# The timetable of the token work of a spectral tower kernel, moved a quarter of a tile earlier

## The chip, the cores and the metric

One core of a Trainium2 chip. The time is the device time of the core, in microseconds (us), for one execution; lower is better. The engines are named PE (TensorE), DVE (VectorE), ACT (ScalarE), POOL (GpSimd) and SP (SyncE).

## The reference

The input is 64 images of 64x64 pixels and 3 channels. A tower (`_L0_tok_ref`) makes of each image a 64x64 map: a linear layer to 32 channels with layer norm, then 4 layers, each a spectral convolution (FFT, 24x12 kept modes, each multiplied by its own 32x32 complex matrix, inverse FFT) plus a 1x1 convolution, layer norm and GELU, and at the end a dense head 32 to 128 to 64 to 1 per pixel. Each row of a map is then a token of 64 numbers: there are 64x64 = 4096 tokens. The tokens pass through

```
h = _layernorm(h + _L0_attn_ref(h, ...))   # causal ReLU attention within an image
h = _layernorm(h + _L0_ffn_ref(h, ...))    # product keys, gather of 16 rows for 8 heads, softmax attention
```

In `_L0_ffn_ref` each token finds, for each of 8 heads, the best 16 of 64x64 product keys, gathers 16 rows of a table of keys and values for each head, sums them with softmax weights to one key and one value, and a causal softmax attention within the image runs over these.

## The kernel before

**The tower** runs in 8 rounds (`GROUPS`) of 8 images. A round has four stages of a spectral layer and a fifth, the dense stage. In a stage of a layer the engines pass 25 step slots (16 steps and 9 to drain) and 13 mode slots (`MODE_SLOTS`); the dense stage has 26 slots. So a round has 4 x 38 + 26 = 178 slots. In this text stage 0 is slots 0 to 37, stage 1 is 38 to 75, stage 2 is 76 to 113, stage 3 is 114 to 151, and the dense stage is 152 to 177. PE makes the products, ACT and DVE take them out of PSUM. In the dense stage the steps of the first four images come first and those of the second four come after them. The rows of the maps go to memory (`tower`) in 8 pairs of steps: PE makes a pair in `fc3_step` (L356), DVE moves it (L675), and SP stores it with 8 DMAs (`store_rows`, L194). Pair n is stored in the slot i = 2n + 10 of the dense stage. Rounds 0 and 1 are written out, rounds 2 to 7 are one loop.

**The token work** (class `Ffn`) runs beside the tower, a tile of 128 tokens (two images) at a time, so 4 tiles a round and 32 in all. It has three parts.

- pre, from `hin` to `pick2sum` (`PRE`): load the rows (SP, L1064), first attention and layer norm, product keys, and on DVE the selection of 16 of 64 (`A`, `B`), the joint list (`best`, `index`) and 16 of it (`C`), and nine operations over 128x1600 numbers that pick the indices (L1316, L1319, L1321). The indices are ready with L1324.
- sums: POOL gathers 16 rows for each of 8 heads (L1083, `pool_group`), 128 gathers a tile, into two buffers of a head each (`GB` = 2). ACT scales the 16 rows of a head in four parts (L1193), DVE folds and sums them (`fold`: L1337; `sum`: L1343 twice and L1347). The sum of a head frees its buffer for the head after next, and POOL waits for that (`s_ws`), and at the first head of a tile also for the indices (`s_idx`).
- post, from `h1Tq` to `store` (`POST`): the second attention over the tile, layer norm (`ln2`), and the store of the result (SP, L1069).

**The order** of the token work on each engine is a table made ahead of time. `tile_events` gives each event of a tile a time in units of a tile (a quarter of a round), counted from the tile's own start; `timetable` turns the times into slots. The sums go by the table `TIME` (how long each slot takes), pre and post by the table `ROOM` (how much room a slot has). At the end of each slot every engine carries out the slot's events in order, in its one queue, so an event that has to wait holds up the tower's work behind it on the same engine. A PE event is a job: all jobs share one PSUM bank, so PE waits before each job until ACT or DVE has read the job before. The events of a tile lie up to three tiles behind the tower, so at the end of the last round the token work that is left runs alone. This is the tail (`Ffn.tail`, table `ORDER_T`): the rest of the sums of five tiles, pre of tiles 28 to 31, post of tiles 26 to 31.

The lines that matter: L275 first product of a round; L283, L284, L296, L303, L312 steps; L407 first product of the modes, L425 mix; L336 `fc1`, L344 `fc2`, L356 `fc3`; L1109 `hT`, L1121 `h1T` and `h1Tq`, L1124 `qpk`, L1129 `sim0` and `sim1`, L1133 `qT`, L1137 `kT`; L1151 `o0` and `o1`; L1238, L1240 and L1242 the selections. In the kernel after the change every line from 868 on has a number higher by one.

## Time and profile before

| | us |
|---|---|
| median of 3 runs | 6834.09 (6821.73 to 6841.02) |
| the profiled execution, its own time | 6840.01 |
| its span, first to last instruction | 6838.2 |
| round 0, without token work | 550.8 |
| round 1 | 736.5 |
| rounds 2 to 7 | 788.7, 784.8, 785.1, 785.9, 777.5, 766.9 |
| tail, from the last `fc3` to the end | 846.0 |

A round is counted from its first L275 to the next round's; the last one ends with its last L356. Outside the span the profiled execution has 1.8 us. The granted TensorE clock is 0.768 of full speed on average over the span. Rows of the profile name engine, line and operation; "idle before" is the time that the engine stood still ahead of the row's instruction, with what ended it.

### The profile page before, as it was taken

How to read it: one execution, taken by the hardware profiler on the slowest of the kernel's cores; microseconds unless marked ns; L12 is line 12 of the kernel's file. 1: busy time of each engine (PE TensorE's matmuls, PEld its weight loads, DVE VectorE, ACT ScalarE, POOL GpSimd, SP SyncE). 2: the span in 40 equal slices, each digit the busy share in tenths (PEclk: the TensorE clock that was granted, in tenths of full speed). 3: DMA queues.
4: the chain of work that ended last, by engine and by line, in shares of the span. 5: the costliest groups of instructions: out<-in, count | busy, mean ns of one | idle time of the engine just before them, and what ended most of it. 6: DMA issues, size and time to landing. Idle time of an engine off the chain costs nothing.

```text
span 6838.2 us, 135984 instructions
## 1 busy us (share of the span) xinstructions
PE 4902.8 (72%) x44522; PEld 3841.9 (56%) x44522; DVE 4540.7 (66%) x14790; ACT 4004.9 (59%) x9660; POOL 4131.8 (60%) x4100
## 2 busy tenths in 40 slices
PE   8888877877778787788778877777778777821111
PEld 7865766466646666376655766366655666411111
DVE  5556776677767776678766776678766777644441
ACT  5555665766566665766656665766657665732322
POOL 0000566676656766666766766567666676577775
PEclk9898887887777777878877777978878877855555
DMA  1000121122112221112211221122211222111111
GB/s 40 22 15 18 55 68 51 54 60 60 58 48 61 61 60 56 54 58 60 63 50 51 65 63 57 42 61 71 60 50 54 60 69 60 39 52 52 52 52 42
DMA packets 182079, 362.72 MB, mean 53 GB/s; under 512 B 88000, under 2 KB 90048, under 8 KB 181184
## 3 DMA queue, kind: packets, MB, share of 16 engines
q0 software_dynamic: 131072, 268.70, 13.8%
q1 hardware_dynamic: 50256, 84.79, 3.9%
q8 instruction: 376, 6.16, 0.4%
q14 instruction: 375, 3.07, 0.1%
HBM read 351.10 MB, written 2.10 MB: 52 GB/s over the span
## 4 chain that ended last, share of the span: by engine, by line
PE 39%; DVE 22%; issue 13%; POOL 13%; ACT 10%; SPq 1%; DMA 1%; DVEq 0%; ACTq 0%; POOLq 0%
POOL ffn L1083 13%; PE psum L312 4%; PE psum L437 4%; PE psum L425 3%; PE psum L447 3%; PE psum L296 3%; DVE dk L716 3%; PE psum L283 3%; PE psum L407 3%; PE psum L284 2%; ACT ffn L1193 2%; PE psum L275 2%; PE psum L344 2%; DVE ffn L1240 2%; PE psum L303 2%
## 5 line engine op out<-in xcount | busy, mean ns | idle before, releaser
L1083 POOL DMA_INDIRECT ffn<-in_kv,ffn x4096 | 4131.6, 1009 | 2670.3 <-issue 1947.1
L1193 ACT ACTIVATE ffn<-ffn 128x128 f32<-128x128 f32 x4096 | 1299.5, 393 | 675.3 <-DMA ffn<-in_kv,ffn 672.2
L623 DVE TENSOR_REDUCE ssq<-sq 128x16 f32<-128x512 f32 x640 | 437.2, 683 | 460.1 <-ACT yz L497 428.2
L283 PEld LDWEIGHTS psum<-wconv,h 128*128 128x128 f32 x4096 | 529.9, 200 | 215.2 <-ACT yz L497 117.0
L494 ACT ACTIVATE sq<-psum 128x512 f32<-128x512 f32 x640 | 380.5, 594 | 441.4 <-PE psum L284 281.6
L283 PE MATMUL psum<-wconv,h 128*128 128x128 f32 x4096 | 585.6, 288 | 51.8 <-ACT yz L497 49.6
L1337 DVE TENSOR_TENSOR ffn<-ffn 128x1024 f32<-128x1024 f32 x256 | 313.2, 1224 | 421.0 <-ACT ffn L1193 408.2
L296 PEld LDWEIGHTS psum<-cst,yz 128*128 128x128 f32 x2560 | 315.3, 152 | 475.0 <-issue 246.5
L312 PE MATMUL psum<-cst,pl 128*128 128x96 f32 x4096 | 570.4, 287 | 14.3 <-DVE pl L662 14.3
L296 PE MATMUL psum<-cst,yz 128*128 128x128 f32 x2560 | 442.1, 299 | 181.5 <-DVE yz L654 95.9
L425 PE MATMUL psum<-xg,wm 32*64 32x32 f32 x18432 | 480.2, 273 | 114.2 <-DVE dk L716 61.5
L716 DVE COPY dk<-psum 32x192 f32<-32x192 f32 x768 | 367.0, 478 | 287.2 <-PE psum L425 262.4
L312 PEld LDWEIGHTS psum<-cst,pl 128*128 128x128 f32 x4096 | 541.5, 206 | 19.8 <-issue 12.8
L425 PEld LDWEIGHTS psum<-xg,wm 32*64 32x64 f32 x18432 | 461.6, 200 | 151.7 <-issue 148.6
L284 PE MATMUL psum<-xg,cst 96*128 96x512 f32 x1024 | 539.2, 608 | 0.0
L572 ACT ACTIVATE dk<-psum 32x192 f32<-32x192 f32 x768 | 373.1, 486 | 280.7 <-PE psum L425 253.0
L662 DVE COPY pl<-psum 128x512 f32<-128x512 f32 x512 | 350.0, 686 | 189.3 <-PE psum L312 186.2
L654 DVE TENSOR_TENSOR yz<-yz,rs 128x512 f32<-128x512 f32 x640 | 436.6, 682 | 2.2
L504 ACT ACTIVATE h<-psum,lnc 128x512 f32<-128x512 f32 x512 | 398.4, 778 | 40.0 <-PE psum L296 36.0
L437 PE MATMUL psum<-cst,dk 128*96 128x64 f32 x1536 | 253.7, 368 | 176.2 <-DVE dk L716 139.7
L497 ACT ACTIVATE yz<-psum 128x512 f32<-128x512 f32 x640 | 379.2, 593 | 0.0
L437 PEld LDWEIGHTS psum<-cst,dk 128*96 128x96 f32 x1536 | 248.2, 279 | 182.7 <-issue 173.7
(145 smaller groups left out, 8906.4 us busy)
## 6 DMA issues: line engine op xcount, KB each, us to landing
wm<-in_modes SPq DMA_DIRECT2D x192, 384.0 KB
ffn<-in_kv,ffn POOLq DMA_INDIRECT x4096
tower<-pl SPq DMA_DIRECT2D x512, 2.0 KB
h<-in_x SPq DMA_DIRECT2D x64, 48.0 KB
ffn<-in_consts SPq DMA_DIRECT2D x1, 1497.0 KB, 8.1
ffn<-tower SPq DMA_DIRECT2D x32, 32.0 KB, 1.7
out<-ffn SPq DMA_DIRECT2D x32, 32.0 KB
cst<-in_consts SPq DMA_DIRECT2D x1, 818.0 KB, 4.5
```

The lines of the kernel that those rows point to most:

```text
L283: mm(y[:, j * P:(j + 1) * P], blk, w, start=(j == 0), stop=False, skip_group_check=True)
L284: last = mm(y, fwi[0:96, (r % 2) * P:(r % 2 + 1) * P], gi[0:96, at:at + BANK], start=False, stop=True, skip_group_check=True)
L296: last = nc.tensor.transpose(t_bank[:, j * P:(j + 1) * P], z[:, j * P:(j + 1) * P], ident)
L312: last = mm(a_bank[at % 2][:, j * 96:(j + 1) * 96], p[:, j * P:(j + 1) * P], fw, start=True, stop=True)
L425: last.append(mm(out, wm[rows, w0:w0 + 64], xs[rows, x0:x0 + 32], start=True, stop=True))
L437: last = mm(out[0:96, m * 64:(m + 1) * 64], m2[:, at:at + 96], cbd2, start=True, stop=True)
L504: A(pixel_run(h, i // 8, i), t_bank.rearrange("p (j x) -> p j x", x=P), fn, scale=lnc[:, 0:1], bias=lnc[:, 1:2]).then_inc(s_h, 1)
L623: V.tensor_reduce(ssq[:, b * 64 + (i % 4) * 16:b * 64 + (i % 4 + 1) * 16], sq[:, (i % 2) * BANK:(i % 2 + 1) * BANK].rearrange("p (a c) -> ...
L654: V.tensor_tensor(z, z, r, ALU.mult).then_inc(s_z, 1)
L716: last = V.tensor_copy(mix_dst(m2, n, part), mix_src(src, part))
L1083: self.nc.gpsimd.indirect_dma_start(out=self.gb[:, at:at + 128], out_offset=None, in_=self.d["kv"], in_offset=bass.IndirectOffsetOnAxis(ap ...
L1193: last = A(row, row, ACT.Identity, scale=self.wt[:, n * TOPK + k:n * TOPK + k + 1])
```

## The change

A constant `EARLY` = -0.25 is added to the time of every event of a tile. All the token work moves a quarter of a tile earlier against the tower, that is 1/16 of a round, some 11 slots. Nothing is added to the work or removed from it, and no operation changes.

```diff
--- before.py
+++ after.py
@@ -864,6 +864,7 @@
 GB = 2
 PARTS = 4
 UNIT = 10000
+EARLY = -0.25
 
 TOP = ["max0", "find0", "drop0", "max1", "find1"]
 PRE = (["hT", "qkv", "att", "ctx", "res1", "ln1", "h1T", "qpk", "sim0"] + ["A" + x for x in TOP] + ["sim1"]
@@ -884,15 +885,15 @@
 def tile_events(tile):
 
 
-    start, end = 0.04, 0.88
+    start, end = EARLY + 0.04, EARLY + 0.88
     events = [(start - 0.03, "hin")]
     events += [(start + (end - start) * n / len(PRE), kind) for n, kind in enumerate(PRE)]
-    events += [(0.65, "expw"), (0.69, "norm")]
+    events += [(EARLY + 0.65, "expw"), (EARLY + 0.69, "norm")]
     for u in range(HEADS):
         for p in range(PARTS):
-            events.append((0.97 + (u + (p + 1) / PARTS) / HEADS, "scale%d%d" % (u, p)))
-        events += [(0.99 + (u + 1) / HEADS, "fold%d" % u), (1.0 + (u + 1) / HEADS, "sum%d" % u)]
-    events += [(at, kind) for kind, at in POST]
+            events.append((EARLY + 0.97 + (u + (p + 1) / PARTS) / HEADS, "scale%d%d" % (u, p)))
+        events += [(EARLY + 0.99 + (u + 1) / HEADS, "fold%d" % u), (EARLY + 1.0 + (u + 1) / HEADS, "sum%d" % u)]
+    events += [(EARLY + at, kind) for kind, at in POST]
     return [((tile + TILES) * UNIT + round(at * UNIT), kind, tile) for at, kind in events]
 
 
```

Two things follow in the table. The first tile of a round (tile 0, 4, 8 and so on) now has its `hin` in slot 170 of the round that makes its rows, and eleven of its events, up to `Amax0`, in slots 170 to 177 of the dense stage. And two heads of sums of each tile come to lie before the point in the tower where they were; round 0, which had no token work, now has eleven events.

On **SP**, in round 0, this is how the load of tile 0 lay against the stores of the maps (L194, 8 to a pair) and the loads of the next round (L159, L161). Before:

```order
L167 DMA lnc<-in_ln 128x2
L194 DMA tower<-pl 4x1x128 x32
L159 DMA h<-in_x 12x1024 x4
L161 DMA h<-in_ones 1x4096
L194 DMA tower<-pl 4x1x128 x32
L159 DMA h<-in_x 12x1024 x4
L161 DMA h<-in_ones 1x4096
L167 DMA lnc<-in_ln 128x2
L1064 DMA ffn<-tower 128x64
```

And now, with L1065 for the L1064 of before:

```order
L167 DMA lnc<-in_ln 128x2
L194 DMA tower<-pl 4x1x128 x32
L159 DMA h<-in_x 12x1024 x4
L161 DMA h<-in_ones 1x4096
L194 DMA tower<-pl 4x1x128 x8
L1065 DMA ffn<-tower 128x64
L194 DMA tower<-pl 4x1x128 x24
L159 DMA h<-in_x 12x1024 x4
```

The load stood behind all stores and behind the first load of round 1. It now stands behind the fifth pair of stores (pair 4) and ahead of the last three.

On **PE**, the end of round 0 and the start of round 1 (L275 on) were:

```order
L344 MATMUL psum<-cw,cst 64x512 x4
L356 MATMUL psum<-z2x,cst 32x512 x2
L356 MATMUL psum<-dk,cst 32x512 x2
L275 MATMUL psum<-wx,h 128x128 x12
L1109 MATMUL psum<-cst,ffn 64x128
L275 MATMUL psum<-wx,h 128x128 x8
```

and now are, with L1120 `res1`, L1122 `h1T`, L1125 `qpk`, L1130 `sim0`:

```order
L1120 MATMUL psum<-ffn 128x64
L344 MATMUL psum<-cw,cst 64x512 x4
L1122 MATMUL psum<-cst,ffn 64x128
L356 MATMUL psum<-z2x,cst 32x512 x2
L356 MATMUL psum<-dk,cst 32x512 x2
L1125 MATMUL psum<-ffn 128x128 x4
L1130 MATMUL psum<-ffn 128x256 x2
L275 MATMUL psum<-wx,h 128x128 x28
```

The jobs `qpk` and `sim0` now stand between the last `fc3` and the first product of the next round. In the loop `kT` of an older tile (L1138) stands between the two. Before, the first job was `hT` (L1109), behind three steps of the new round.

On **DVE**, the end of the loop and the start of the tail were:

```order
L1337 TENSOR_TENSOR ffn<-ffn 128x1024
L736 REGISTER_ALU
L736 COMPARE_AND_BRANCH
L1343 TENSOR_TENSOR ffn<-ffn 128x512
L1343 TENSOR_TENSOR ffn<-ffn 128x256
L1347 TENSOR_TENSOR ffn<-ffn 128x2x64
L1254 SCALAR_TENSOR_TENSOR ffn<-psum,ffn 128x128
L1337 TENSOR_TENSOR ffn<-ffn 128x1024
```

and now are, with L1338 `fold`, L1239 the selection `Amax0`, L1344 and L1348 `sum`:

```order
L1338 TENSOR_TENSOR ffn<-ffn 128x1024
L1267 REGISTER_ALU
L1239 MAX ffn<-ffn 128x8 x8
L1212 REGISTER_ALU
L736 REGISTER_ALU
L736 COMPARE_AND_BRANCH
L1344 TENSOR_TENSOR ffn<-ffn 128x512
L1344 TENSOR_TENSOR ffn<-ffn 128x256
L1348 TENSOR_TENSOR ffn<-ffn 128x2x64
```

Before, the first sum of the tail was head 7 of tile 26, with the 40 heads of tiles 27 to 31 behind it. Now it is head 1 of tile 27, with 38 heads behind it.

The events of a round in the loop, before and after, by their slots (tiles of the round are called first to fourth): the indices of the first tile are done in slot 38 and now in 29, of the second in 89 (70), of the third in 134 (119), of the fourth in 173 (163). The scaling of their head 0 begins in slot 45 (34), 91 (80), 139 (125) and slot 0 of the next round (167). The buffer of the second tile's head 0 is free with the sum of head 6 of the tile before it, slot 85 (74). The three jobs `qpk`, `kT`, `sim` in a row stood in slots 16, 103 and 144, and now stand in 176 and 177, 94 and 137. `expa` stood in slots 30, 71, 122 and 165, and now stands in 22, 66, 107 and 152.

## Rows read from the trace of the kernel before

**Rows 1.** Windows by round (columns in the first line), and the tail as the last.
```profile
core 0: us, PE busy (x) PEld busy (x) DVE busy (x) ACT busy (x) POOL busy (x), PEclk, DMA share, GB/s
16.00:566.80 550.80, 498.08 (x5185) 394.39 (x5185) 293.50 (x636) 308.82 (x565) 0.00 (x0) 0.90 0.06 19
566.80:1303.30 736.50, 580.32 (x5436) 452.01 (x5436) 529.55 (x1768) 450.99 (x1037) 392.03 (x393) 0.81 0.17 50
...
2876.80:3661.90 785.10, 618.29 (x5564) 484.19 (x5564) 565.83 (x1848) 499.01 (x1208) 519.47 (x513) 0.79 0.20 57
...
5992.20:6838.20 846.00, 142.51 (x509) 109.37 (x509) 317.62 (x1293) 251.69 (x812) 617.15 (x634) 0.50 0.17 50
```

**Rows 2.** Windows of the gathers alone (L1083): in the tail, and after its last gather.
```profile
5992.20:6802.40 810.20, 617.15 (x634) 0.50 0.18 52
6802.40:6838.20 35.80, 0.00 (x0) 0.50 0.01 3
...
6150.00:6314.20 164.20, 125.30 (x128) 0.50 0.18 52
```

**Rows 3.** Groups of instructions on DVE in the tail: the last addition of each head.
```profile
L1347 DVE TENSOR_TENSOR ffn<-ffn 128x128 f32<-128x128 f32 x41 | 13.2, 323 | 1.4
```

**Rows 4.** Windows of round 0: steps of a mid stage, dense stage.
```profile
126.30:190.50 64.20, 60.65 (x443) 50.58 (x441) 41.40 (x97) 38.80 (x72) 0.00 (x0) 1.00 0.06 20
...
453.60:566.80 113.20, 98.90 (x548) 38.76 (x545) 49.57 (x106) 76.14 (x129) 0.00 (x0) 1.00 0.01 4
```

**Rows 5.** Windows of round 4: steps of stages 0, 1 and 3, dense stage last.
```profile
2876.80:2974.50 97.70, 85.46 (x467) 75.66 (x467) 67.80 (x243) 59.28 (x145) 68.19 (x68) 0.69 0.21 62
...
3045.60:3126.40 80.80, 71.94 (x502) 59.35 (x499) 64.71 (x186) 62.16 (x151) 62.20 (x62) 0.98 0.22 67
...
3344.90:3440.70 95.80, 74.11 (x488) 61.66 (x485) 77.96 (x215) 64.97 (x163) 67.08 (x64) 0.89 0.19 58
...
3515.60:3661.90 146.30, 114.69 (x592) 47.43 (x589) 99.57 (x310) 108.89 (x241) 89.20 (x91) 0.91 0.16 44
```

**Rows 6.** Groups of instructions by line, whole span: part of a selection, a pick operation.
```profile
L1240 DVE FIND_INDEX8 ffn<-ffn 128x8 uint32<-128x64 f32 (+1 forms) x1536 | 295.3, 213 | 0.3
...
L1316 DVE TENSOR_TENSOR ffn<-ffn 128x1600 f32<-128x1600 f32 (+2 forms) x128 | 153.4, 1219 | 0.4
```

**Rows 7.** Timeline of SP in the dense stage of round 4: stores of pair 4.
```profile
3629.92 6.48 SPq L194 DMA_DIRECT2D tower<-pl  x8
```

**Rows 8.** Timeline of PE there: the token job of slot 171.
```profile
3632.98 1.10 PE L1151 MATMUL psum<-ffn 128*128 128x64 f32 x8
```

**Rows 9.** Timeline of the start of round 5: load of tile 20 and the hT that waits.
```profile
3671.62 0.34 SPq L1064 DMA_DIRECT2D ffn<-tower  x1
...
3673.37 0.40 PE L1109 MATMUL psum<-cst,ffn 128*64 128x128 f32 x1 [3.68 <-DMA ffn<-tower]
```

**Rows 10.** Timeline of the turn from round 4 to round 5.
```profile
3661.92 2.07 PE L275 MATMUL psum<-wx,h 32*128 32x128 f32 x8 [4.96 <-issue]
```

**Rows 11.** Timeline of round 4, stage 0, slot 16: three jobs in a row, then the tower.
```profile
2942.66 1.16 PE L1124 MATMUL psum<-ffn 64*128 64x128 f32 x8
...
2946.15 2.04 PE L1129 MATMUL psum<-ffn 128*128 128x256 f32 x4 [0.78 <-ACT ffn L1175]
...
2947.99 1.06 PE L296 MATMUL psum<-cst,yz 128*128 128x128 f32 x4
```

**Rows 12.** Timeline of ACT at the first head of tile 13.
```profile
3251.17 0.99 ACT L1193 ACTIVATE ffn<-ffn 128x128 f32<-128x128 f32 x3 [5.64 <-DMA ffn<-in_kv,ffn]
```

**Rows 13.** Windows of PE around the turn, with its granted clock (after the count).
```profile
3621.00:3658.60 37.60, 30.94 (x181) 1.00 0.17 48
3658.60:3709.80 51.20, 44.20 (x184) 0.50 0.28 81
```

**Rows 14.** Timeline of PE in the dense stage: four L344 behind a wait.
```profile
3598.09 1.98 PE L344 MATMUL psum<-dk,cst 128*64 128x512 f32 x4 [6.27 <-ACT dk L532]
```

**Rows 15.** Timeline of PE there at full clock: four L344.
```profile
3631.97 1.08 PE L344 MATMUL psum<-cw,cst 128*64 128x512 f32 x4
```

## The prediction

> **What bounds the kernel now.** I read the windows by round first [rows 1]. A round without token work takes 550.8 us, the first with token work 736.5, a full one 785.1; then 846.0 us of tail, in which PE works 142.5 us. So four tiles of token work beside the tower cost 785.1 - 550.8 = 234 us, 58.6 a tile, and the same work alone costs more. The gathers alone [rows 2] say why: a tile takes 164.2 us in the tail for 128 gathers, one every 1.28 us without a pause, and POOL ends 810.2 us after the last `fc3`, 35.8 us before the end. The tail goes at the pace of POOL. Its 41 last additions of a head [rows 3] are head 7 of tile 26 and the 40 heads of tiles 27 to 31, at 164.2 / 8 = 20.5 us each.
>
> In a round no engine is full: in [rows 1] PE is busy 618 of 785 us, DVE 566, ACT 499, POOL 519. The stages [rows 4, 5] show what token work does to them: a mid stage's steps take 64.2 us without it (41.4 of DVE) and 80.8, or 95.8, with it (64.7, or 78.0, of DVE); that is 16.6 us for 23.3 of DVE more (0.71) and 31.6 for 36.6 (0.86). A stage's steps pay about 0.8 us for each us of DVE's token work. The dense stage pays 146.3 - 113.2 = 33.1 us for 50.0 (0.66); here all of PE, DVE and ACT rise.
>
> **The change, term by term.** Nothing is added to the work. The shift moves it in three ways.
>
> *1. Out of the tail.* By the table, 39 heads are left where 41 were, and POOL, at work ahead of the sums, has the last five of tile 27 and the 32 of tiles 28 to 31 before it: it has head 2 in its buffer and waits for the sum of head 1. That sum comes after the jobs `qpk`, `kT`, `sim0` and after `Amax0` on DVE. In [rows 11] the three jobs take 2942.66 to 2948.19, 5.5 us; with ACT's read, the fold, eight maxima and the sum I take 11 us after the last `fc3`. So POOL ends at 11 + 37 x 20.5 = 770 us instead of 810.2: **-40 us**. Post of the last tile is the same 35.8. Pre of tiles 28 to 31 lies beside the gathers, as now: DVE is busy 317.6 of 846.0 us in the tail [rows 1].
>
> *2. Into rounds 0 and 1.* A quarter of a tile more, at 58.6 a tile, is 14.6 us. Its pre part is DVE-light (0.8 x 4 us), but it is a chain of waits at the end of round 0: the wait for the load (term 3) and two jobs between the last `fc3` and the next L275, together some 10 us. Round 1 gets two heads of scaling and sums and three jobs of post, 8 us by the difference, and loses its own late `hT`. I take 10 + 8 = **+18 us**; between 8 (only DVE's work counts) and 30 (every wait counts in full).
>
> *3. Within rounds 2 to 7*, the same work at another place, six times:
>
> - The load. SP now has `hin` behind the eight stores of pair 4. In round 4 those run 3629.92 to 3636.40 [rows 7]. At the start of a round the load is issued 0.5 us after SP is free and `hT` runs 1.75 us after the issue (3671.62 to 3673.37) [rows 9], so `hT` would run at 3638.7. PE comes to its job of that slot at 3632.98 [rows 8]. PE waits 5.7 us there, and with it `fc1` and `fc2` behind it in its queue; ACT and DVE have up to a slot of work left, so the wait is worth 3 to 6 us. The wait of 3.68 us at the start [rows 9] goes. Net +1.5. SP's stores of pairs 5 to 7 are behind the load by under 1 us, and nobody waits for them in the dense stage.
> - The three jobs in a row. They held the tower from 2942.66 to 2947.99 in slot 16 [rows 11], 5.3 us. They now stand at the turn, where PE already stood 4.96 us [rows 10] for DVE and the branch. What follows the jobs there is the same branch, so about as much is lost as is saved: 0, between -3 and +1.
> - The indices. The second tile's indices now come four slots before their buffer is free, where they came four after it. ACT's wait of 5.64 us for that tile's first gathers [rows 12], which stood in its queue before the last steps of stage 2, goes. -3, as ACT has some slack; nearest to that row, not to zero.
> - DVE's work by stage. I priced each token event by rows such as [rows 6] (a part of a selection is eight finds of 0.21 us or the like, a pick operation 1.2 us on average) and added them by slot in both tables: steps of stage 0 +15 us, of stage 1 +12, of stage 2 -3, of stage 3 -16; mode slots -14, +1, +7, +17; dense stage -17. In steps that is +8 x 0.8 = +6. In mode slots PE's jobs, which hold up the mix, fall by 4 us, which offsets the +11 of DVE. The dense stage gives back something, but five jobs of post move into slots 160 to 165, where PE has its most tower work. I take -5 for the dense stage and +1 for the modes: +2.
>
> Sum 1.5 + 0 - 3 + 2 = +0.5 a round, **+3 us** for six; bounds of -6 and +7 a round, from these same rows taken at their ends.
>
> **The sum:** -40 + 18 + 3 = -19 us on the profiled execution's 6840.0, 6821. The median of the runs, 6834.1, is 5.9 below it, so 6815 us for the median. A measurement of this kernel can tell about 0.3% from no change, 20.5 us: the forecast lies at that bound, between 6797 and 6833 (three us a round either way), so it is parted between faster and same.
>
> **The clock.** PE ran at 2.4 GHz until 1.6 us behind its last `fc3` of round 4 and then at 1.2 GHz for 51.2 us [rows 13]. In the dense stage a wait of 6.27 us ahead of four L344 [rows 14] has them at 1.98 us where four at full clock take 1.08 [rows 15]. The Trainium skill (TensorE: Matmul & The Clock Gate, Part 1) says that the clock follows how busy PE has been, that idle time throttles it and sustained work releases it. By that rule the new wait speaks against this change: it would cost its stretch twice. This is the first rival.
>
> **The rivals.**
>
> - *A: the wait for the load costs the clock.* Eight rounds, each with a stretch of some 10 us of dense work at 1.2 instead of 2.4 GHz; PE works about two thirds of that time, so +5 us a round, +40 in all: 6855. For it: [rows 14] shows just this behind a wait of like length. Against: that wait was ACT's, and PE in the last dense slots has gaps of 1 us anyway and kept 2.4 GHz for the last 37.6 us [rows 13]. Chance 0.15.
> - *B: the other side. DVE is overloaded in the steps of stages 0 and 1, and the relief elsewhere isn't worth anything.* Its place is the drain slots 16 to 24 of stage 0, in which seven parts of selections, the joint list and the first picks now follow each other. Price: (15 + 12) x 0.8 = +22 a round, less 5 for the modes of stage 0: +17 in place of my +0.5, or +102 for six, 6914. From +3.7 a round the gain of the tail is gone (22 / 6), from +7 the kernel is slower by more than the bound. For it: PE waits for DVE's copies in every drain slot. Against: stage 3, with the most DVE work (78.0) is also the longest, 95.8 us [rows 5], so relief has counted at the same rate. Chance 0.13.
> - *C: the rounds gain.* The index wait goes in full (-5.6), the turn's jobs are hidden in the branch's 4.96 us (-5) and keep PE's clock up over the turn: -5 a round in place of +0.5, -30 for six: 6782. Chance 0.2.
> - *D: the change doesn't do what it says.* The timetable is ahead, but POOL isn't: the tower's last slots outrun the gathers, and the tail begins with as many left. Then only terms 2 and 3 remain: 6855. Against: POOL waits for sums and indices in every round and is busy 519 of 785 us. Chance 0.04.
>
> **How the numbers follow.** The forecast has 0.48, of which 0.24 is faster than the bound and 0.24 same. C adds 0.2 to faster, part of it being less than its full price: 0.19 and 0.01. A gives 0.08 same and 0.07 slower, D 0.03 and 0.01, B 0.01 same and 0.12 slower. Faster 0.43, same 0.37, slower 0.20. The range leaves out most of B (0.1) and the far end of C and A: 6770 to 6862.
>
> **What would show it.** In the profile after: a tail of 39 last additions and 802 to 810 us from the last `fc3`, POOL at 1.28 us a gather in it; a wait of 5 to 6 us before `hT` in the dense stage and none at the start of a round; no gap of 4 us of ACT before the second tile's first scaling; stage 0's and 1's steps longer by some 10 us each, stage 3's shorter by as much; rounds 2 to 6 within 3 us of 785. It is wrong if a full round is longer by 7 us or more (B, or A if the dense stage's matmuls double), or the tail is not shorter by 36 to 46.

## The result

The changed kernel takes 6848.97 us (median of 20 runs, 6827.73 to 6880.37), the kernel before 6834.25 us (20 runs, 6820.44 to 6845.21) on the same chip: a ratio of 1.0027, 95% interval 1.0017 to 1.0037, which is 12 to 25 us slower. The forecast was 6815 us, 19 us faster. The profiled execution took 6848.95 us, its span 6847.1. Windows of the changed kernel follow: rounds 0, 1 and 4, the whole tail, then the tail split at its last gather. The columns are those of [rows 1], which with [rows 2] is what they are set beside:

```profile
16.00:578.30 562.30, 505.83 (x5211) 398.84 (x5211) 296.10 (x651) 310.34 (x571) 0.00 (x0) 0.89 0.06 19
578.30:1333.20 754.90, 598.39 (x5449) 469.87 (x5448) 533.80 (x1777) 459.88 (x1071) 429.67 (x430) 0.79 0.19 52
...
2915.00:3700.10 785.10, 625.18 (x5565) 489.74 (x5565) 565.06 (x1848) 497.76 (x1208) 515.22 (x512) 0.79 0.21 57
...
6049.80:6847.10 797.30, 132.69 (x491) 102.42 (x487) 308.76 (x1270) 240.51 (x776) 577.94 (x598) 0.51 0.19 50
...
6049.80:6810.80 761.00, 118.43 (x435) 90.65 (x431) 299.57 (x1244) 233.18 (x751) 577.90 (x598) 0.51 0.20 52
6810.80:6847.10 36.30, 14.26 (x56) 11.77 (x56) 9.19 (x26) 7.33 (x25) 0.04 (x1) 0.50 0.01 3
```

The tail is 48.7 us shorter: 598 gathers are left where 634 were, and they go at 761.0 / 598 = 1.27 us each. The rounds take all of it and more. Round 0 is 11.5 us longer and round 1 18.4. Rounds 2 to 7 take 4716.7 us together; in two profiles of the kernel before they took 4688.9 and 4698.9, so the change costs 23 us there, and two profiles of one kernel can differ by 10. Stages of round 4 of the changed kernel, steps of stages 0, 1 and 3 and the dense stage, the answer to [rows 5]:

```profile
2915.00:3004.30 89.30, 75.26 (x433) 67.33 (x433) 79.67 (x335) 60.07 (x153) 62.85 (x62) 0.73 0.23 62
...
3067.20:3159.10 91.90, 76.69 (x484) 61.99 (x482) 74.77 (x291) 60.59 (x146) 67.01 (x68) 0.90 0.22 62
3159.10:3228.80 69.70, 51.50 (x766) 47.25 (x767) 49.61 (x136) 37.95 (x100) 38.45 (x40) 0.60 0.21 57
...
3383.40:3477.50 94.10, 79.27 (x501) 65.12 (x499) 66.89 (x158) 62.31 (x151) 72.92 (x70) 0.89 0.23 63
...
3546.70:3700.10 153.40, 121.90 (x622) 53.55 (x620) 86.00 (x186) 111.27 (x249) 96.18 (x95) 0.89 0.17 44
```

DVE's work moved in the direction that was priced, though mostly by less (steps of stage 0 +12 us, of stage 1 +10, of stage 3 -11, dense stage -14, where +15, +12, -16 and -17 were priced). The time did not follow it: stage 0's steps, with 12 us more, are 8.4 shorter; stage 3's, with 11 less, are 1.7 shorter; stage 1's are 11.1 longer; the dense stage, with 14 less, is 7.1 longer. The granted clock of stage 1's steps is 0.90 of full, where [rows 5] has 0.98. The load in the dense stage, timeline of SP, PE and ACT in round 4, beside [rows 7 to 9]:

```profile
3656.10 6.51 SPq L194 DMA_DIRECT2D tower<-pl  x8
3663.05 0.37 SPq L1065 DMA_DIRECT2D ffn<-tower  x1
...
3665.07 0.39 PE L1110 MATMUL psum<-cst,ffn 128*64 128x128 f32 x1 [6.40 <-DMA ffn<-tower]
3665.49 0.27 ACT L1176 ACTIVATE ffn<-psum 64x128 f32<-64x128 f32 x1 [4.82 <-PE psum L1110]
...
3667.54 1.97 PE L344 MATMUL psum<-dk,cst 128*64 128x512 f32 x4
```

```profile
3655.00:3662.10 7.10, 3.67 (x20) 1.00 0.27 68
3662.10:3672.30 10.20, 6.78 (x23) 0.50 0.09 23
```

The second fence is windows of PE alone, the granted clock behind the count. The wait is there (6.40 us), and during it PE falls from 2.4 to 1.2 GHz for 10.2 us. The Trainium skill (TensorE: Matmul & The Clock Gate, Part 1) says that idle time throttles the clock; the trace agrees.

Last, the turn, timeline of PE, beside [rows 10]:

```profile
3691.16 2.07 PE L1125 MATMUL psum<-ffn 64*128 64x128 f32 x8
...
3694.11 1.09 PE L1138 MATMUL psum<-cst,ffn 128*128 128x128 f32 x4 [0.87 <-ACT ffn L1176]
...
3695.97 2.04 PE L1130 MATMUL psum<-ffn 128*128 128x256 f32 x4 [0.78 <-ACT ffn L1176]
...
3700.05 1.22 PE L275 MATMUL psum<-wx,h 32*128 32x128 f32 x4 [2.03 <-issue]
```

From the end of the last `fc3` (3691.2) to the next L275 it is now 8.8 us, where it was 4.96: +3.9. PE is at 1.2 GHz in it (granted clock 0.50 from 3691.2 to 3700.0).

### The profile page after: what moved, and what is told of

The parts are those of the page before. It is cut to its first block, busy times and chain, and to the rows that moved or that the text cites. A ratio compares the mean times of both kernels' runs of the same rounds, so it can differ in the third digit from the quotient of the medians.

```text
span 6847.1 us, 135980 instructions
## 1 busy us (share of the span) xinstructions
PE 4992.7 (73%) x44522; PEld 3918.0 (57%) x44522; DVE 4534.6 (66%) x14790; ACT 3995.2 (58%) x9660; POOL 4094.0 (60%) x4100
## 4 chain that ended last, share of the span: by engine, by line
PE 33%; DVE 25%; POOL 16%; issue 15%; ACT 8%; DMA 1%; SPq 1%; DVEq 1%; ACTq 0%; POOLq 0%
POOL ffn L1084 16%; PE psum L437 4%; PE psum L407 3%; PE psum L312 3%; DVE dk L716 3%; PE psum L425 3%; PE psum L447 2%; DVE ffn L1241 2%; PE psum L283 2%; PE psum L284 2%; PE psum L344 2%; PE psum L296 2%; DVE pl L662 2%; ACT ffn L1194 2%; DVE ffn L1239 2%
## 5 line engine op out<-in xcount | busy, mean ns | idle before, releaser
L1338 DVE TENSOR_TENSOR ffn<-ffn 128x1024 f32<-128x1024 f32 x256 | 312.7, 1221 | 540.5 <-ACT ffn L1194 531.5
L283 PE MATMUL psum<-wconv,h 128*128 128x128 f32 x4096 | 596.2, 291 | 67.9 <-ACT yz L497 67.7
L312 PE MATMUL psum<-cst,pl 128*128 128x96 f32 x4096 | 595.6, 295 | 31.3 <-DVE pl L662 31.3
L312 PEld LDWEIGHTS psum<-cst,pl 128*128 128x128 f32 x4096 | 564.5, 214 | 40.0 <-issue 32.8
L284 PE MATMUL psum<-xg,cst 96*128 96x512 f32 x1024 | 558.3, 628 | 0.0
L662 DVE COPY pl<-psum 128x512 f32<-128x512 f32 x512 | 350.4, 684 | 154.5 <-PE psum L312 141.8
L716 DVE COPY dk<-psum 32x192 f32<-32x192 f32 x768 | 366.8, 478 | 99.3 <-PE psum L425 75.4
L303 PE MATMUL psum<-cst,h 128*128 128x128 f32 x2048 | 340.4, 293 | 32.5 <-DVE pl L662 32.3
L1176 ACT ACTIVATE ffn<-psum 128x512 f32<-128x512 f32 (+1 forms) x352 | 166.9, 474 | 318.2 <-DVE ffn L1272 84.8
```

The costliest lines, as they stand in the source:

```text
L283: mm(y[:, j * P:(j + 1) * P], blk, w, start=(j == 0), stop=False, skip_group_check=True)
L284: last = mm(y, fwi[0:96, (r % 2) * P:(r % 2 + 1) * P], gi[0:96, at:at + BANK], start=False, stop=True, skip_group_check=True)
L312: last = mm(a_bank[at % 2][:, j * 96:(j + 1) * 96], p[:, j * P:(j + 1) * P], fw, start=True, stop=True)
L662: V.tensor_copy(pl[:, (i % 2) * BANK:(i % 2 + 1) * BANK], b_bank[i % 2]).then_inc(s_bD, 1)
L716: last = V.tensor_copy(mix_dst(m2, n, part), mix_src(src, part))
```

## The experiments

Four theories. *1*: the load's wait in the dense stage costs the rounds. *2*: the jobs at the turn do. *3*: the place of DVE's work does (rival B of the prediction, in small). *4*, formed later: ACT's hold at `sim1`, the time that ACT stands at the copy of the scores `sim1` because DVE still reads the buffer. In all, 16 runs. The sums by part, from windows like those above (us; the last column is the ratio to the kernel before on the same chip, with its 95% interval):

| kernel | rounds 0+1 | rounds 2-7 | tail | ratio |
|---|---|---|---|---|
| before, twice | 1287.3; 1286.8 | 4688.9; 4698.9 | 846.0; 845.3 | 1 |
| changed | 1317.2 | 4716.7 | 797.3 | 1.0027 (1.0017 to 1.0037) |
| changed, load earlier | 1311.7 | 4686.1 | 803.8 | 0.9964 (0.9953 to 0.9976) |
| before, second scores buffer | 1288.8 | 4674.8 | 843.0 | 0.9980 (0.9969 to 0.9991) |
| changed, second scores buffer | 1321.8 | 4672.6 | 798.1 | 0.9970 (0.9954 to 0.9985) |
| changed, both, twice | 1298.9; 1303.3 | 4641.9; 4645.0 | 799.6; 799.7 | 0.9924; 0.9918 (0.9902 to 0.9940) |
| half as early, load earlier | 1287.7 | 4644.1 | 823.8 | 0.9944 (0.9931 to 0.9956) |
| before, no picks | 1274.1 | 4528.6 | 826.7 | 0.9713 (0.9700 to 0.9727) |
| changed, no picks | 1279.4 | 4625.3 | 787.7 | 0.9811 (0.9798 to 0.9824) |

The parts are those of one profiled execution, the ratio is that of the medians, and the two can tell different sizes: the profiled execution of the half shift took 6773.29 us where the median of its runs is 6796.19, and the first of "changed, both" 6758.01 where it is 6780.95. Of the other rows none is more than 7 us off its median.

And the mean of rounds 2 to 6 by stage (steps, modes of stages 0 to 3, then the dense stage):

| kernel | st 0 | | st 1 | | st 2 | | st 3 | | dense | round |
|---|---|---|---|---|---|---|---|---|---|---|
| before | 95.6 | 69.5 | 82.7 | 63.2 | 89.2 | 68.2 | 95.9 | 75.3 | 144.7 | 784.4 |
| before, second scores buffer | 94.2 | 69.9 | 80.2 | 63.0 | 90.0 | 68.1 | 95.8 | 74.6 | 145.2 | 781.1 |
| changed | 89.2 | 62.5 | 92.1 | 69.4 | 92.1 | 63.1 | 95.8 | 70.0 | 153.9 | 788.0 |
| changed, second scores buffer | 89.0 | 63.4 | 89.7 | 69.1 | 90.0 | 62.3 | 95.5 | 68.9 | 152.8 | 780.7 |
| changed, load earlier | 89.3 | 64.1 | 89.5 | 69.8 | 91.8 | 63.6 | 97.4 | 70.2 | 145.9 | 781.7 |
| changed, both | 89.6 | 65.0 | 90.3 | 69.3 | 89.8 | 61.7 | 97.1 | 67.4 | 145.0 | 775.3 |
| the same, selection later | 89.7 | 65.0 | 84.2 | 73.3 | 91.1 | 64.3 | 93.4 | 67.0 | 144.9 | 772.9 |
| before, no picks | 97.6 | 65.6 | 81.2 | 62.9 | 79.8 | 68.7 | 86.2 | 75.4 | 139.2 | 756.5 |
| changed, no picks | 89.3 | 59.7 | 92.5 | 67.2 | 92.3 | 62.5 | 90.1 | 70.0 | 149.1 | 772.7 |

**The kernel before, once more**, for the spread of a profile.

> The kernel before once more, for a second profile of it: how far its own rounds move from one execution to another. Every theory expects rounds 2 to 5 within 3 us of the first profile (788.7, 784.8, 785.1, 785.9). If rounds 6 and 7, which were 777.5 and 766.9 in the first, come out near 785 and 775, then the 10 us each by which these two were longer after the change were the luck of the first profile and not the change's work.

One run, 6848.68 us beside a median of 6844.48 there. Rounds 6 and 7 are again shorter than the others (777.6 and 773.3), so that is a trait of the kernel.

**The load a slot earlier**, ahead of pair 4's stores:

```diff
         s = max(s, ready.get(chain, 0))
+        if kind == "hin" and tile % TILES == 0:
+            s -= 1
```

> After the change, with the load of a round's first tile one slot earlier (169), so that SP issues it ahead of the eight stores of pair 4. Theory 1 (the wait of 6.4 us for this load in the dense stage, and the PE clock that falls behind it, is what eats the gain): the wait goes, the dense stage is 5 to 8 us shorter in all 8 rounds, 40 to 60 us in all, 6790 to 6810. Theory 2 (the jobs at the turn) and theory 3 (the same DVE work at another place of the round): the slack in ACT and DVE took the wait, 6840 to 6849, at most 10 us less. My own term for it was 5.2 us a round, 42 in all.

6821.70 us beside 6844.48, ratio 0.9964; the changed kernel has 1.0027. The difference is 0.63%, 43 us (33 to 54), 5.4 in each of eight rounds. By the profiles the eight rounds give 36 us (4.5 each) and the tail is 6.5 longer. Timeline of SP in round 4 of this kernel; its `hT` then has no wait for the DMA:

```profile
3626.99 0.42 SPq L1067 DMA_DIRECT2D ffn<-tower  x1
3627.72 14.80 SPq L194 DMA_DIRECT2D tower<-pl  x11
```

On average the dense stage falls by 8.0 us, to about what it is in the kernel before; other places lengthen by 1.7. Theory 1 holds, and this is already faster than both kernels.

**The turn's jobs behind the turn** (`qpk` to slot 0, `sim0` and `Amax0` to slot 1):

```diff
+        first = (tile // TILES + 1) * SLOTS
+        if tile % TILES == 0 and kind in ("qpk", "sim0", "Amax0"):
+            s = max(s, first + (kind != "qpk" and tile // TILES + 1 < GROUPS))
```

> After the change, with qpk, sim0 and Amax0 of a round's first tile moved from slots 176 and 177 behind the turn, to slots 0 and 1 of the next round (kT of the older tile stays in 176). Theory 2 (these jobs stand between the last fc3 and the next L275 and cost 4 us there, and keep the turn at 1.2 GHz): 3 to 5 us less a round, 25 to 40 in all, 6810 to 6825. Theory 1 and 3: they cost in slots 0 and 1 what they cost at the turn, 6840 to 6855.

6867.20 us, ratio 1.0032 (1.0017 to 1.0047), no gain over 1.0027. In round 4 the dense stage falls from 153.4 to 148.8 and stage 0 rises from 152.2 to 160.3: the jobs cost the same or more where they went. The turn itself is back at 5.0 to 5.2 us, so the 3.9 us there are saved, and the round gains nothing by it. Of stage 0's 8.1 us, 5.0 are in its modes (62.9 to 67.9), and that stage comes in two such lengths without any change (last section). Theory 2 falls as an account of the loss, which is what the prediction's 0 said in effect.

**`kT` out of the turn**, on top of the earlier load:

```diff
+        if kind == "kT" and tile % TILES == 2 and s < GROUPS * SLOTS:
+            s -= 1
```

> The changed kernel with the first tile's load a slot earlier, and the job kT of the third tile a slot earlier too, so that two jobs instead of three stand between the last fc3 and the next round's first matmul. If the turn pays for each job there (8.8 us from the last fc3 to the next L275 with three jobs, 5.0 with none): 1 to 1.5 us less at each of seven turns, 6810 to 6815 in a run where the changed kernel with the earlier load alone is at 6822. If the job costs the same wherever it stands (as the three jobs moved behind the turn did): no difference from 6822.

6816.12 us beside 6833.10, ratio 0.9968 (0.9957 to 0.9980), the same as 0.9964 without it. The turn is 5.9 to 6.4 us at the ends of rounds 2 to 6, where it was 7.2 to 9.0 without this edit, and the dense stage 144.4 on average, 1.5 shorter; but the mean round is 782.3 where it was 781.7. What is saved at the turn is again lost elsewhere.

**The first tile's pre back in the next round**, with its sums pressed together to fit (0.85 of their spacing):

```diff
+    back = -EARLY if tile % TILES == 0 else 0
+    start, end = EARLY + back + 0.04, EARLY + back + 0.88
...
+    if back:
+        events = [(0.9 + 0.85 * (at - 0.75) if kind[0:4] in ("scal", "fold") or kind[0:3] == "sum" else at, kind)
+                  for at, kind in events]
```

> After the change, with pre of a round's first tile back in its old slots (0 to 38), so that the dense stage has nothing of it and round 0 nothing at all; the sums of that tile are pressed together to slots 41 to 80, all else as after the change, the tail too. Theories 1 and 2 (the cost lies in the dense stage and at the turn): round 0 is 550.8 again, the dense stages 146 again, 6800 or below. Theory 3 (the cost lies in where DVE's work of the tiles stands, stage 1 above all): round 0 gains 11 us back, the rest stays, about 6835.

7024.99 us, ratio 1.0268 (1.0249 to 1.0287). Round 0 is 550.5 again, as the edit wants, and the dense stage 137.5, not the 146 that was expected but 7 below the kernel before. Full rounds take 805 to 813, as the steps of stages 0, 1 and 2 rise to 101 to 103. The edit changed more than what was to be measured (that it is the pressed sums is likely and not shown), so this run decides nothing between the theories.

**No picks**, in both kernels: the nine operations of a tile that pick the indices (L1316 and on) are left out, and the gathers take the first sixteen candidates, so these two kernels fetch other rows and their output is not the reference's. An early return in the function does it:

```diff
+            if kind != "pick2sum":
+                return
+            rows = lambda x, n: x[:, :].rearrange("p (h n) -> p h n", h=HEADS)[:, :, 0:n]
+            link(V.tensor_copy(rows(self.fi, TOPK), rows(self.cidx, TOPK)))
+            V.tensor_copy(self.iu[:, j * 128:(j + 1) * 128].bitcast(U32), self.fi).then_inc(self.s_idx, 1)
+            return
```

> The kernel before with the nine pick operations of a tile left out (the gathers take the first sixteen candidates of each row instead, so the output differs); about 14 us of DVE less for each tile, 56 a round. It is half of a pair, with the changed kernel without picks: the pair's difference is what tells. Alone: if a us of DVE's token work costs 0.8 us of a round, rounds 2 to 7 come to about 740 us and the whole to about 6530. If DVE's work is mostly covered by the tower and only its waits in chains count (picks are behind no job of PE), rounds come to 765 or more and the whole to about 6700. The tail goes at POOL's pace and stays at 846.

> The changed kernel with the same picks left out, the other half of the pair. Theory 3 (where DVE's work stands is what the full rounds lose: more of it in the steps of stages 0 and 1): the picks are what the shift moves into stage 1, so without them stage 1's steps are no longer than in the kernel before without picks (there +11 us a round with them), and rounds 2 to 7 together are at most the load's 5 us a round above it, +20 to +30 falling to +10 or below is not asked of the load; the whole is 15 us or more less than the kernel before without picks, a ratio of 0.998 or below. Rival (the loss is in waits that have nothing to do with how much DVE works: the load, the turn, the gathers): rounds 2 to 7 are again 20 to 30 us longer together, the tail 45 to 49 shorter, rounds 0 and 1 30 longer, and the ratio is again 1.001 to 1.003.

6643.99 and 6704.87 us beside 6833.10: without picks the change costs 61 us, not 15. Rounds 2 to 7 are then 97 us longer than in the kernel before without picks, where with picks it is 23: in the full rounds picks are not what the change loses by, and it moved them to places where they cost less. In rounds 0 and 1 it is the other way: the change costs 5 us there without picks and 30 with them. Windows of round 4 without picks, first the kernel before (steps of stage 2), then the changed one (modes of stage 0, steps and modes of stage 1):

```profile
3108.00:3187.30 79.30, 70.42 (x497) 58.17 (x495) 58.29 (x143) 59.48 (x146) 59.61 (x60) 0.98 0.22 65
```

```profile
2928.40:2986.00 57.60, 48.14 (x780) 43.51 (x780) 29.66 (x65) 34.94 (x87) 36.34 (x39) 0.70 0.25 69
2986.00:3078.60 92.60, 76.75 (x483) 62.11 (x481) 74.85 (x291) 60.59 (x146) 67.68 (x69) 0.89 0.22 62
3078.60:3147.10 68.50, 52.70 (x765) 48.50 (x766) 35.58 (x125) 38.04 (x100) 37.19 (x40) 0.60 0.21 58
```

This gives the price of DVE's work by place. In steps of stages 2 and 3 of the kernel before, 14 us less of DVE (stage 2 of round 4: 58.3 us where it was 72.3) make the mean stage 9.4 and 9.7 us shorter: 0.7 us for a us. In stage 3's steps of the changed kernel 6.3 less make 5.7 (0.9). In mode slots of stages 0 and 1 of the changed kernel 11.8 us less (29.7 where it was 41.5) make 2.8 (0.24), and 14.0 less (35.6 where it was 49.6) make 2.2 (0.16). In the dense stage it is 13.1 to 14.0 for 4.8 to 5.5, 0.4 in both. Stage 1's steps hold no picks (74.85 us of DVE with or without), so my expectation for them was ill-founded; what it left was the question what they wait for.

**A second buffer for the scores.** The chain there, timeline of round 4 of the changed kernel, DVE, ACT and PE at the end of stage 1's steps:

```profile
3137.60 0.22 DVE L1241 FIND_INDEX8 ffn<-ffn 128x8 uint32<-128x64 f32 x1
3137.92 0.23 DVE L1272 CAST ffn<-ffn 128x128 f32<-128x128 uint32 x1
...
3138.18 0.60 ACT L1176 ACTIVATE ffn<-psum 128x512 f32<-128x512 f32 x1 [3.71 <-DVE ffn L1272]
...
3139.93 0.68 DVE L662 COPY pl<-psum 128x512 f32<-128x512 f32 x1
...
3143.21 0.22 DVE L1241 FIND_INDEX8 ffn<-ffn 128x8 uint32<-128x64 f32 x1
...
3144.97 1.23 DVE L1338 TENSOR_TENSOR ffn<-ffn 128x1024 f32<-128x1024 f32 x1 [0.18 <-DVE ffn L1241]
3146.23 1.15 DVE L1344 TENSOR_TENSOR ffn<-ffn 128x512 f32<-128x512 f32 x2
...
3147.62 0.68 DVE L662 COPY pl<-psum 128x512 f32<-128x512 f32 x1
...
3148.36 1.12 PE L303 MATMUL psum<-cst,h 128*128 128x128 f32 x4 [4.68 <-DVE pl L662]
...
3151.17 0.33 ACT L515 ACTIVATE cw<-psum 128x192 f32<-128x192 f32 x1 [5.96 <-PE psum L312]
```

Two things are to be seen. ACT's copy of `sim1` (L1176) writes the buffer that DVE still reads for `sim0` (until L1272), so ACT stands 3.71 us with the tower's copies behind it. This wait is what the text calls the hold. And in slot 57 one selection, a fold, a sum and two operations of post meet on DVE, 7.0 us from one of the tower's copies L662 to the next, while PE stands 4.68 us. Both waits are the same with picks left out. The hold of ACT exists in the kernel before too; waits for the line in round 4, before and changed:

```profile
  DVE ffn L1271: 11.9, 3
```

```profile
  DVE ffn L1272: 11.5, 3
```

The same size and number: before, 4.9 us of it lie in stage 0's drain and the rest in mode slots; now they lie in the drain slots of stage 1's and stage 2's steps (3.7, 4.3) and in stage 3's mode slots (3.5). Theory 4 is that only the place changed, and with it the weight. The edit gives `sim1` a buffer of its own:

```diff
...
-                 "sim1": (self.sims, b),
+                 "sim1": (self.simB, b),
...
-                top = 2 * t + int(kind[3])
+                top = 2 * t - 1 + int(kind[3])
...
-            self.top16(dve, kind[1:], self.sims, vals, idx, NK)
+            self.top16(dve, kind[1:], self.simB if p else self.sims, vals, idx, NK)
```

> The kernel before with a second buffer for the scores: sim1 is copied into its own, so ACT no longer stands at that copy until DVE has made its last operation on sim0 (three waits of 4.9, 5.5 and 1.5 us in round 4, 11.9 in all, in its queue between the tower's copies). Theory 4 (this hold is what the shift moves to a dear place, the drain steps of stage 1, from mode slots and a stage's last slots): the kernel before gains little, 0 to 2 us a round, 6820 to 6835. Rival (a hold of ACT costs the same wherever it stands): it gains as much as the changed kernel does, 3 us a round or more each, 6810 or below. If ACT has slack at all of them: nothing here and nothing there.

> The changed kernel with the second buffer for the scores; nothing else, the load's wait stays. Theory 4: the hold of 3.7 us in stage 1's drain slots goes, with PE's wait of 4.7 and ACT's of 6.0 us behind it, so stage 1's steps fall from 91.9 to 85 us, and stage 2's (a hold of 4.0) from 91.1 to 88: 4 to 8 us a round, 6795 to 6820 where the changed kernel is at 6849. Rival: no more than in the kernel before with the same edit, 6835 to 6849.

6818.27 and 6811.17 us beside 6835.30. ACT no longer waits for DVE at this copy in either. The kernel before gains 14 us (6 to 21), the changed one 0.57%, 39 (27 to 51): 25 us more, give or take 15. Rounds 2 to 7 of the two are then alike (4674.8 and 4672.6) where they were 23 apart. The total agrees with theory 4. The places do not. Stage 1's steps in round 4 stay at 91.5, since behind the hold PE still waits for slot 57's DVE work. On average they fall by 2.4 (two of the five rounds fall to 88), but in the kernel before, which has no hold in them, they fall by 2.5 as well. Stage 2's steps fall by 2.1, the rest is small parts elsewhere. So that the hold weighs more by standing in the drain of stage 1 or 2 is not shown; that its removal is worth more in the changed kernel is.

> The changed kernel with the load a slot earlier and the second buffer. If the two costs are apart, the gain of each adds: 6822 less what the changed kernel gains by the second buffer alone; by theory 4 6770 to 6795, by its rival 6810 to 6822.

> The changed kernel with the load a slot earlier and the second scores buffer once more, the control of the run above on the same chip: 6775 to 6790.

6780.95 and 6769.63 us, ratios 0.9924 and 0.9918: the two costs are apart and their gains nearly add (43 and 39 us make 0.012; measured is 1.0027 - 0.9921 = 0.0106). This is a second measure of the hold: with the load early its removal gives 0.9964 - 0.9921 = 0.0043, 29 us, so 16 us more than in the kernel before, give or take 14.

**Half as early**: `EARLY` = -0.125, `hin` of the first tile five slots earlier, which puts it ahead of pair 4's stores.

> The timetable an eighth of a quarter round ahead instead of a quarter of one, and the first tile's load put ahead of pair 4's stores. If the sizes go with the shift: rounds 0 and 1 together +12 (half of the 24 of the changed kernel with an earlier load), the tail 20 to 24 us shorter (one head of 20.5 us and half a chain), rounds 2 to 7 between 0 and -6: in all 6830 to 6840, between the kernel before and the changed kernel with an earlier load (6822). If what the shift gives in the rounds comes from the index buffer being free at once at a full quarter and not before, rounds 2 to 7 are not shorter, and the time is 6845 or above. If the first tile's first jobs inside the dense stage are what costs rounds 0 and 1 their +24 (a chain of waits, not a share of work), half of the shift costs the same there: +20 or more, 6845 to 6855.

6796.19 us beside 6833.10, ratio 0.9944, faster than any size named for it. The tail is 22.2 shorter, as expected; rounds 0 and 1 cost nothing (+0.4). Rounds 2 to 7 gain 50 us in the profile, but that execution is 23 us below its median, and the ratio is worth 38 us in all, which leaves some 16 for these rounds. What a shift costs does not go with its length. With the second buffer:

> The timetable half as early, the load ahead of pair 4's stores, and the second buffer for the scores. Half as early alone has two holds, of 5.1 us in stage 1's drain and 7.3 in its mode slots. By theory 4: 2 to 5 us a round less than 6796, 6760 to 6780. By its rival: 6785 to 6800.

6784.98 us, ratio 0.9947 (0.9928 to 0.9966): nothing, against theory 4's 2 to 5 us a round, though the half shift has 12.4 us of the hold in a round too: 5.1 in the drain of stage 1's steps, the place that theory 4 calls dear, and 7.3 in stage 3's mode slots (the expectation puts both in stage 1). So a hold of ACT can weigh nothing, even there; why isn't settled.

> The timetable three sixteenths of a quarter round ahead, between the half shift (an eighth) and the change (a quarter), its first load three slots earlier, ahead of pair 4's stores. If the gain goes smoothly with the shift, the time lies between the half shift's 6796 and the 6822 of the changed kernel with an earlier load: 6800 to 6818, the tail 12 us shorter than the half's 824 (half of a head of 20.5), rounds 2 to 7 between 4644 and 4686 together. If which operations happen to meet in a slot decides, it may lie on either side, 6775 or 6835.

This is `EARLY` = -0.1875, three sixteenths of a tile, with `hin` of the first tile three slots earlier. 6783.17 us beside 6827.51, ratio 0.9939 (0.9922 to 0.9956), below the expected interval: tail 812.0, rounds 0 and 1 1286.1, rounds 2 to 7 4662.0. Again nothing in rounds 0 and 1. The tail goes smoothly (846, 824, 812, 797 to 804), the rounds do not.

**The selection out of stage 1's drain**, on top of both edits:

```diff
+        if kind == "Bmax0" and s % SLOTS == 57:
+            s += 5
```

> The changed kernel with the load a slot earlier and the second scores buffer, and the second tile's selection on its second scores (40 small operations, some 8 us of DVE) moved from the drain slots of stage 1 to its first mode slot. Stage 1's steps are 8 to 10 us longer than in the kernel before, with 10 us more of DVE in them, and neither the picks nor the hold of ACT are what they wait for. If it is DVE's selections there: stage 1's steps fall from 90 to 83 or 84 us, its modes rise by up to 5, and the time is 10 to 40 us below the control's 6781. Rival (the sums of the heads or the jobs of the other tiles that stand in those slots): steps stay at 88 to 91 and the modes get longer, 6781 or above.

Steps of stage 1 in round 4, with the control's row first:

```profile
3019.60:3107.30 87.70, 72.48 (x484) 58.65 (x482) 72.95 (x277) 60.86 (x146) 66.12 (x68) 0.94 0.23 64
```

```profile
3017.40:3101.30 83.90, 72.33 (x483) 58.45 (x481) 68.84 (x244) 60.77 (x146) 62.24 (x62) 0.96 0.22 64
3101.30:3173.80 72.50, 50.13 (x765) 46.03 (x766) 55.24 (x186) 37.78 (x100) 39.76 (x41) 0.62 0.20 55
```

On average over rounds 2 to 6 the steps fall by 5.9 us from the control's 90.1 to 84.2, and the modes rise by 4.6 from 68.7 to 73.3, just as expected of DVE's selections; but 6768.56 us, ratio 0.9916 (0.9900 to 0.9932), is the control's 0.9918. So the selections are what lengthens stage 1's steps, and moving them to the modes gains nothing.

> The half shift (6796) with the same selection moved two slots on, out of stage 1's last drain slot. If DVE's selections in the drain are the price: stage 1's steps fall from 90 to 87, 6775 to 6790. If not: 6796 or above.

The half shift with its selection two slots on: 6807.60 us, ratio 0.9972 (0.9957 to 0.9987), slower than 0.9944; stage 1's steps go from 89.8 to 91.5. What helped the steps at one shift hurts at another.

## Why the prediction was wrong

It forecast 19 us faster; measured is 12 to 25 slower, within the range but on the other side of no change. By its own steps:

- **Term 1, the tail**: -40 forecast, -48.7 measured. Right in mechanism and pace, 9 us too small: I let POOL wait 11 us for the sum of head 1, and it stood 1.8 us for sums in the whole tail.
- **Term 2, rounds 0 and 1**: +18 forecast, +30 measured, at the upper bound that I had named. I counted the load's wait once, at the end of round 0, and round 1 has it as well. That is not the whole: with the load early alone these rounds are still +24; with the second buffer in both kernels they are +33, and with the load early besides +10 and +14. Without picks in both kernels they are +5. Which of them made the 12 us is not settled.
- **Term 3, the load**: a wait of 5.7 us, taken at 5.2, was forecast; it is 6.40 and costs 5.4 a round by the medians, 4.5 by the profiles. Right. The clock fell as rival A said, but the price of both together is what the sum had for the wait alone, so A is not the cause of the miss.
- **Term 3, the turn and the indices**: 0 and -3. The three jobs cost 3.9 at the turn and are gone from slot 16; moving them gained no time, so 0 isn't contradicted. ACT's single wait of 5.64 us [rows 12] is gone, but ACT's waits for gathers in round 4 went from 13.3 us in five to 17.5 us in twelve. The credit of -3 was not there as waits.
- **Term 3, DVE by stage**: +6 in steps, +1 in modes, -5 in the dense stage. The us of work came with the signs that were priced and sizes within 5 us; their worth did not. With the hold out of both kernels and the dense stage's load wait out of the changed one, the steps together are 6.6 us a round longer, the modes 12.2 shorter and the dense stage the same. With the removed waits of stage 0 (3.7 for `hT`, 5.3 for three jobs) and of the indices (3) my sum had the steps at -6, the modes at +1 and the dense stage, with the turn, at 0. So the steps were priced 12 us too low and the modes 13 too high, and the two cancel. Most of the error in steps is stage 3: 16 us of relief at 0.8 were to give 13 a round, and its steps are 1.3 longer (95.8 and 97.1; in the change alone 95.9 and 95.8). One price of 0.8 was wrong: stage 1 paid 0.9 (9.4 for 10), stage 0 less than 3 us for 12 even when the removed waits are added back, stage 3 gave back nothing; with the picks taken out it is 0.7 to 0.9 in steps of stages 2 and 3, 0.2 in mode slots and 0.4 in the dense stage.
- **What failed** is term 3, +3 us for rounds 2 to 7: they are +23 by the profiles and about +34 by the medians (from the forecast of -19 to the measured +15 are 34; term 2 is short by 12 and the tail is 9 better, which leaves 31 for term 3). The worth of DVE's work was wrong by place, as the item above has it; in the profiles those errors cancel, and by the medians some 3 us a round are left to them (see the figures below this list). The part that the sum lacked altogether, and that an experiment found, is the hold of ACT at `sim1`. It is an order of three instructions on two queues, in the profile before with 11.9 us a round, and I priced it at nothing because nothing of it is added. Its removal is worth 25 us (10 to 40) more in the changed kernel than before, or 16 (2 to 30) by the pair with the load early. That this is a matter of the place where it stands is my reading and isn't shown: the half shift's hold costs nothing.
- **PE's clock beside the steps** was not in the sum either, and no run holds it still. In rounds 2 to 7 PE is busy 3679 and 3697 us in the two profiles before and 3753 in the changed kernel, with as many matmuls (14 fewer of 33384). In stage 1's steps of round 4 the granted clock is 0.98 before and 0.90 now: an estimate from these two figures and the lengths is 3 and 18 us at 1.2 GHz, and 15 us at half speed can cost PE up to 7 of the 11 us by which they are longer. With the selection moved it is 0.96 and 83.9 us. So part of what is put down to DVE's us, or to the hold, may be the clock that fell in the waits; this rival is not separated from them.

Rival B asked for stage 0's and 1's steps longer by 12 and 10 us a round, and for a relief elsewhere that is worth nothing. Of the steps only stage 1's are longer; in stage 3's the relief was indeed worth nothing. Without the load's wait and the hold the full rounds gain 5.2 us each by the profiles (4643 against 4675), where the same sum without the load says 4.7. By the medians it is less: the two kernels are 0.0059 or 40 us apart, the tail gives 43 of it and rounds 0 and 1 take 12, which leaves 9 us, 1.5 a round, give or take 2, so some 3 a round less than the sum. The agreement of the first figure is one of a total over parts that were wrong one by one, and partly luck.

What stays open: how much of the full rounds' loss is PE's clock, why the half shift's holds weigh nothing, and why shifts of an eighth and of three sixteenths cost rounds 0 and 1 nothing. Larger shifts were not tried.

The quickest version found is the changed kernel with the load a slot earlier and a second scores buffer, 6770 to 6781 us, 0.8% below the kernel before; with the selection moved as well it is the same.

## What to carry to other kernels

When a timetable is shifted against another stream, list the waits between the queues that are already there (an engine's copy that waits for another engine's last read of one buffer) and don't take their price as unchanged: here their sum in us stayed (11.9 and 11.5 a round), and what their removal gained did not (14 and 39 us). Put a load that another engine waits for ahead of a burst of stores in the same queue; here it gave 43 us. Try two or three sizes of a shift: here one part of the gain goes smoothly with it and the other does not.

## What the runs showed of the hardware

PE's clock fell from 2.4 to 1.2 GHz in a wait of 6.4 us in the midst of dense work and was back after 10.2 us; with the wait removed the dense stage's granted clock is 0.95 of full, where it was 0.89. Stages of one kernel also come in two or three lengths from round to round, at the same work. Stage 0's modes in rounds 2 and 4 of the changed kernel with both edits:

```profile
1403.60:1465.50 61.90, 47.93 (x780) 43.37 (x780) 41.38 (x74) 35.13 (x87) 40.59 (x39) 0.69 0.22 64
2954.40:3021.50 67.10, 53.73 (x780) 47.35 (x780) 41.52 (x74) 35.17 (x87) 44.18 (x44) 0.62 0.22 63
```

DVE and ACT have the same work in both and the same time for it. The granted clock is 0.69 in the short one and 0.62 in the long one, and PE is busy 5.8 us longer for the same 780 matmuls: the lengths go with the time that PE spends at 1.2 GHz. Stage 1's steps do the same, 87.7 us at a clock of 0.94 in round 4 of the control (its row stands above) and 91.7 at 0.89 in its round 5. I had read such differences as effects of a change; they are as large as most terms of the sum.
